# Router weights applied to the hidden activations, expert sums in PSUM, position scores added on VectorE

**Profiler page.** The page is one execution under the profiler, slowest core; times in us unless marked ns, Lnnn a source line. Parts: engine busy times, 40 slices in busy tenths (PEclk is TensorE's granted clock), DMA queues, the critical chain, the costliest instruction groups (busy, mean ns, idle before and its releaser), DMA issues.

```text
span 300.9 us, 6006 instructions; the slowest of 8 cores (294.0 to 300.9 us)
## 1 busy us (share of the span) xinstructions
PE 250.6 (83%) x1976; PEld 183.4 (61%) x1976; DVE 206.5 (69%) x546; ACT 142.7 (47%) x511; POOL 107.9 (36%) x155
## 2 busy tenths in 40 slices
PE   0519999989887949777768956999999999999994
PEld 0508676767765827353324624677767779788883
DVE  1433766898597595864415875467767899988886
ACT  2012777773575543547858776344443333221220
POOL 3319408533232566879344898200000020000000
PEclk9978999999999886957959998699999999999999
DMA  5999100000000966598966599103540000100001
GB/s 111 254 284 304 66 1 2 3 0 3 1 2 21 285 177 216 173 287 274 294 193 181 165 278 279 49 2 105 161 128 28 1 3 2 35 2 0 2 1 37
DMA packets 42782, 33.21 MB, mean 110 GB/s; under 512 B 2432, under 2 KB 41600, under 8 KB 42624
## 3 DMA queue, kind: packets, MB, share of 16 engines
q1 hardware_dynamic: 42320, 32.74, 37.1%
q10 hardware_dynamic: 432, 0.08, 0.1%
HBM read 21.28 MB, written 11.53 MB: 109 GB/s over the span
## 4 chain that ended last, share of the span: by engine, by line
PE 55%; DMA 17%; DVE 10%; ACT 7%; issue 5%; SPq 4%; POOL 1%; DVEq 0%; ACTq 0%
PE bank L875 12%; PE bank L896 12%; DMA rel_scratch<-rel_rows 7%; PE bank L716 7%; DMA rel_shifted<-rel_scratch 6%; DMA shape_constants<-in_fixed 4%; PE bank L801 4%; ACT probs L957 4%; PE bank L813 4%; PE bank L788 4%; PE bank L781 3%; DVE t L1225 2%; PE bank L743 2%; PE bank L828 2%; PE bank L769 1%
## 5 line engine op out<-in xcount | busy, mean ns | idle before, releaser
L957 ACT ACTIVATE probs<-bank,neg_max 128x128 f32<-128x128 f32 x160 | 56.3, 365 | 29.7 <-DVE neg_max L1148 18.0
L1225 DVE SCALAR_TENSOR_TENSOR t<-bank,gate,t 128x256 f32<-128x256 f32 x124 | 53.3, 478 | 12.1 <-PE bank L896 8.7
L896 PE MATMUL bank<-vals_hi,q_own 128*128 128x256 f16 x256 | 49.3, 274 | 1.2 <-DVE t L1225 0.7
L1009 ACT ACTIVATE q_own<-bank 128x512 f16<-128x512 f32 x32 | 19.1, 598 | 54.5 <-PE bank L896 40.4
L1148 DVE TENSOR_REDUCE neg_max<-bank 128x4 f32<-128x512 f32 x40 | 27.4, 686 | 21.4 <-PE bank L790 17.2
L636 POOL TENSOR_TENSOR var<-mean_var,eps 128x1 f32<-128x1 f32 x28 | 7.0, 249 | 82.5 <-DVE mean_var L1054 82.1
L896 PE MATMUL bank<-vals_lo,q_own 128*128 128x256 f16 x128 | 35.0, 274 | 0.0
L957 ACT ACTIVATION_READ_ACCUMULATOR probs<-bank,neg_max 128x1 f32 x160 | 32.6, 204 | 0.0
L896 PEld LDWEIGHTS bank<-vals_hi,q_own 128*128 128x128 f16 x256 | 25.3, 99 | 6.8 <-issue 2.7
L788 PE MATMUL bank<-rel_shifted,shape_constants 128*128 128x512 f32 x32 | 20.9, 740 | 10.2 <-DMA rel_shifted<-rel_scratch 10.2
L801 PE MATMUL bank<-shape_constants,probs 128*128 128x128 f32 x160 | 26.2, 288 | 2.8 <-ACT probs L957 1.5
(11 more groups left out here) (134 smaller groups left out, 472.0 us busy)
## 6 DMA issues: line engine op xcount, KB each, us to landing
rel_scratch<-rel_rows SPq DMA_DIRECT2D x16, 512.0 KB, 4.6
rel_shifted<-rel_scratch SPq DMA_DIRECT2D x16, 256.0 KB, 4.1
keys_staged<-in_keys SPq DMA_DIRECT2D x24, 128.0 KB, 3.7
vals_staged<-in_values SPq DMA_DIRECT2D x12, 256.0 KB, 4.4
qk_stack<-qk_scratch SPq DMA_DIRECT2D x4, 512.0 KB, 7.3
cross_weights<-in_cross_weights SPq DMA_DIRECT2D x2, 512.0 KB, 8.8
ragged_weights<-in_ragged_weights SPq DMA_DIRECT2D x1, 1024.0 KB, 14.3
relative_weights<-in_relative_weights SPq DMA_DIRECT2D x2, 512.0 KB, 10.2
```

The source lines that it names most:

```text
L896: ins = nc.tensor.matmul(banks[bank][:, t * D:(t + 1) * D], hT[q % 2][hp][:, j * width + t * P:j * width + (t + 1) * P], vals[vp][:, e, :] ...
L957: ins = nc.scalar.activation(pr[:, k % 2, i, :], score_part(k, i), ACT.Exp, bias=nmax[:, k % 2, i:i + 1], accum_out=sums[:, b, h:h + 1])
L1225: nc.vector.scalar_tensor_tensor(acc[:, b], part, own, acc[:, b], ALU.mult, ALU.add).then_inc(y_added, 1)
```

**Starting point.**

| | us |
|---|---|
| median of 3 runs (304.7 to 306.24) | 304.94 |
| the profiled execution's own time | 302.68 |
| its span, slowest core | 300.9 |
| TensorE busy | 250.6 (83%) |
| VectorE busy | 206.5 (69%) |
| ScalarE busy | 142.7 (47%) |
| GpSimd busy | 107.9 (36%) |

**Computes.**

```python
ac = jnp.einsum('bihd,bjhd->bhij', q, k)
bd_full = jnp.einsum('bihd,phd->bhip', q, p)
rel = jnp.arange(Ss)[:, None] - jnp.arange(Ss)[None, :] + (Ss - 1)
bd = bd_full[:, :, jnp.arange(Ss)[:, None], rel]
att = jax.nn.softmax((ac + bd) * scale, axis=-1)
attn_out = jnp.einsum('bhij,bjhd->bihd', att, v).reshape(Bs, Ss, Ds) @ wo
src = src + attn_out
x2 = _layernorm(src, ln2_g, ln2_b)
sel = jax.nn.sigmoid(x2 @ sel_w)
scores, idx = jax.lax.top_k(sel, K)                       # 4 of 32 experts
gate = (jax.nn.one_hot(idx, E, dtype=sel.dtype) * scores[..., None]).sum(-2)
h = jax.nn.relu(jnp.einsum('bsd,edh->bseh', x2, keys))    # all 32 experts, 128 wide
moe_out = jnp.einsum('bseh,ehd,bse->bsd', h, values, gate)
return src + moe_out
```

**Change tried.** Three things. (1) The router weights of each batch row are transposed on TensorE, stored to DRAM, and read back as tiles that hold four experts' weights on every partition (`fan`). VectorE applies the relu and the weight to a pair's hidden activations in one operation; ScalarE makes the high part from that result and GpSimd the low part. All experts' outputs of a group then accumulate in one PSUM bank, and VectorE adds the sum to the residual once per batch row. The rings of hidden parts are three deep instead of two. (2) The identity matmul is gone; VectorE adds the content scores in PSUM to the position scores in SBUF, and the maximum and the exponential read that sum. The load of the next position scores waits for the exponentials instead of the scores. (3) The scheduler has the new stages, other assumed durations, arrivals and latencies, and gives the squares and decayed sums a later place, so the order on every engine changes. The transposed inputs and projections share one PSUM bank throughout.

```diff
+FAN = 4
+FANS = E // FAN
+FAN_RING = 3
+HIDDEN_RING, GATED_RING = 3, 2
...
+SUMS_BANK, QK_BANK, SHARED_BANK, REL_BANK = 2, 3, 4, 6
...
-STAGE_HASTE = dict.fromkeys(WEIGHTS, -60000)
+STAGE_HASTE = dict.fromkeys(WEIGHTS, -60000) | dict.fromkeys(("square", "decayed", "decayed_copy"), 60000)
 PATIENCE, IDLE = 500, 10
-LATENCY = 170
+LATENCY, PE_LATENCY = 140, 220
 DMA_START, DMA_END = 650, 900
...
-FETCHES = dict(shape_constants=(8000, 550), context=(9000, 1460), table=(13500, 1460), ragged=(16000, 2920), relative_qk=(26000, 1460), relative_vo=(30000, 1460), router=(34000, 180))
-STAGE_START = 25000
+FETCHES = dict(shape_constants=(7000, 800), context=(8000, 1900), table=(9000, 1900), ragged=(10000, 3400), relative_qk=(22000, 1700), relative_vo=(26000, 1700), router=(30000, 300))
+STAGE_START = 16000
...
+            add("pe", "scores", n, u, 540 if rel else 650, ([("load", n, 0)] if rel else [("place", n, 0)]) + ([("exp" if DIRECT[user] else "shift", *unit(user))] if user >= 0 else [])
                 + ([("copy_pT", *unit(k - 1))] if not DIRECT[k] and k and DIRECT[k - 1] else []))
-            add("dve", "max", n, u, 600, [("scores", n, u)])
+            if rel:
+                add("dve", "shift", n, u, 600, [("scores", n, u), ("rel_load", n, u)])
+            add("dve", "max", n, u, 600, [("shift", n, u) if rel else ("scores", n, u)])
...
+        if CHUNK * c % FAN == 0:
+            f = FANS * group + CHUNK * c // FAN
+            add("sp", "gate_load", f, 0, 500, [("gate_store", last, 0), ("gated", (f - FAN_RING + 1) * FAN // CHUNK - 1, 0)], moves=1900)
         user = last_in_bank(hidden_bank, q)
-        first = [("hid_low", user, 0)] if user >= 0 else [("exp", *unit(unit_index(STEPS if q else LATE, 0) - 1))]
-        add("pe", "hidden", q, 0, 1300, [("split_low", c, 0), ("expert_low", last, 0)] + first)
-        add("act", "hid_high", q, 0, 500, [("hidden", q, 0), ("outputs", q - 2, 1)])
-        add("dve", "hid_low", q, 0, 600, [("hid_high", q, 0)])
+        first = [("gated", user, 0)] if user >= 0 else [("exp", *unit(unit_index(STEPS if q else LATE, 0) - 1))]
+        add("pe", "hidden", q, 0, 1310, [("split_low", c, 0), ("expert_low", last, 0)] + first)
+        add("dve", "gated", q, 0, 700, [("hidden", q, 0), ("gate_load", FANS * group + CHUNK * c // FAN, 0), ("hid_low", q - GATED_RING, 0)])
+        add("act", "hid_high", q, 0, 600, [("gated", q, 0), ("outputs", q - HIDDEN_RING, 1)])
+        add("pool", "hid_low", q, 0, 1180, [("hid_high", q, 0)])
         for i in range(CHUNK):
-            user = last_in_bank(output_bank, q, i)
-            first = [("added", user, i)] if user >= 0 else [("copy_pT", *unit(unit_index(LATE if q == 0 else STEPS, 0) - 1)), ("rel_copy", step(RELATIVE, B - 1) if q else -1, 7)]
-            add("pe", "outputs", q, i, 650, [("hid_low", q, 0), ("split_low", c, 1)] + first, takes=4 if q == i == 0 else None)
-            add("dve", "added", q, i, 760, [("outputs", q, i), ("choose", last, 0)])
+            first = [] if c or i else [("rel_copy", step(RELATIVE, B - 1), 7)] if group else [("copy_pT", *unit(unit_index(LATE, 0) - 1))]
+            add("pe", "outputs", q, i, 650, [("hid_low", q, 0), ("split_low", c, 1)] + first)
+        if c == CHUNKS - 1:
+            for b in range(group * GB, (group + 1) * GB):
+                add("dve", "finish", b, 0, 500, [("outputs", q, CHUNK - 1)])
 
 
     for key, (engine, ns, result, inputs, takes, frees) in stages.items():
@@ -305,7 +314,7 @@
 
...
-                        sp.wait_ge(scores_done, unit_index(step(RELATIVE, b - 1), u) + 1)
+                        sp.wait_ge(probs_ready, unit_index(step(RELATIVE, b - 1), u) + 1)
...
+                def store_gates(n):
+                    b = batch(n)
+                    sp.wait_ge(gT_copied, b + 1)
+                    sp.dma_start(gate_scratch[b // GB, :, b % GB * S:(b % GB + 1) * S], gateT[:, b]).then_inc(gate_stored[b // GB], 16)
+
+                def load_gates(f):
+
+                    group, part = f // FANS, f % FANS
+                    sp.wait_ge(gate_stored[group], 16 * GB)
+                    if f < FAN_RING:
+
+                        sp.wait_ge(o_done, step(CROSS, B - 1) + 1)
+                    wait(sp, h_gated, (f - FAN_RING + 1) * FAN // CHUNK)
+                    src = bass.AP(gate_scratch, (group * E + part * FAN) * GB * S, [[0, P], [1, FAN * GB * S]])
+                    sp.dma_start(fan[f % FAN_RING][:].rearrange("p e s -> p (e s)"), src).then_inc(fan_loaded[f % FAN_RING], 16)
...
+                def hidden_low(q):
+
+                    pool.wait_ge(h_hi, q + 1)
+                    hi, lo = hT[q % HIDDEN_RING]
+                    nc.gpsimd.tensor_tensor(lo[:], gated[q % GATED_RING][:], hi[:], ALU.subtract).then_inc(h_ready, 1)
...
-                    pe.wait_ge(rel_loaded[u], 16 * (b + 1))
-                    nc.tensor.matmul(banks[score_banks(k)[0]], m["ident"], bd[:, u].rearrange("p h s -> p (h s)"), start=True, stop=False)
                     for i, (r, t, p, h) in enumerate(members(n, u)):
-                        ins = nc.tensor.matmul(score_part(k, i), stack[half(p), b % STACKS, 0, r, t, :], stack[half(p), b % STACKS, 1, r, t, :], start=False, stop=i == 3)
+                        ins = nc.tensor.matmul(score_part(k, i), stack[half(p), b % STACKS, 0, r, t, :], stack[half(p), b % STACKS, 1, r, t, :], start=True, stop=True)
...
+                def gates_T(n):
+                    b = batch(n)
+                    pe.wait_ge(gates_ready, b + 1)
+                    take(SHARED_BANK, "gates")
+                    nc.tensor.matmul(psG, gate[:, b], m["ident"], start=True, stop=True).then_inc(gT_done, 1)
...
-                    e = CHUNK * (q % CHUNKS) + j
-                    bank, user = output_bank(q, j), last_in_bank(output_bank, q, j)
+
+                    group, c = q // CHUNKS, q % CHUNKS
+                    e, hidden_parts = CHUNK * c + j, hT[q % HIDDEN_RING]
                     pe.wait_ge(h_ready, q + 1)
-                    pe.wait_ge(lo_split, 2 * (q % CHUNKS) + 2)
-
-                    if user >= 0:
-                        pe.wait_ge(y_added, GB * (CHUNK * user + j + 1))
-                    elif bank in last_turn:
-                        take(bank, None)
-                    elif bank == REL_BANK:
-                        pe.wait_ge(rel_copied, 8 * B)
-                    else:
-                        copied(pe, unit_index(STEPS if q else LATE, 0) - 1)
+                    pe.wait_ge(lo_split, 2 * c + 2)
+                    if e == 0:
+
+                        if group:
+                            pe.wait_ge(rel_copied, 8 * B)
+                        else:
+                            copied(pe, unit_index(LATE, 0) - 1)
                     for t in range(GB):
                         for i, (hp, vp) in enumerate(passes):
-                            ins = nc.tensor.matmul(banks[bank][:, t * D:(t + 1) * D], hT[q % 2][hp][:, j * width + t * P:j * width + (t + 1) * P], vals[vp][:, e, :],
-                                                   start=(i == 0), stop=(i == len(passes) - 1))
+
+                            ins = nc.tensor.matmul(banks[sum_bank(group)][:, t * D:(t + 1) * D], hidden_parts[hp][:, j * width + t * P:j * width + (t + 1) * P], vals[vp][:, e, :],
+                                                   start=(e == t == i == 0), stop=(e == E - 1 and t == GB - 1 and i == len(passes) - 1), skip_group_check=True)
...
+                        own_scores = score_part(k, i) if DIRECT[k] else bd[:, u, i, :]
+                        ins = nc.scalar.activation(pr[:, k % 2, i, :], own_scores, ACT.Exp, bias=nmax[:, k % 2, i:i + 1], accum_out=sums[:, b, h:h + 1])
...
-                    act.wait_ge(h_done, q + 1)
-
-                    wait(act, y_done, CHUNK * (q - 1))
-                    nc.scalar.activation(hT[q % 2][0][:], banks[hidden_bank(q)], ACT.Relu).then_inc(h_hi, 1)
+                    act.wait_ge(h_gated, q + 1)
+
+                    wait(act, y_done, CHUNK * (q - HIDDEN_RING + 1))
+                    nc.scalar.activation(hT[q % HIDDEN_RING][0][:], gated[q % GATED_RING][:], ACT.Copy).then_inc(h_hi, 1)
...
+                def add_shifted(n, u):
+                    k, b = unit_index(n, u), batch(n)
+                    dve.wait_ge(scores_done, k + 1)
+                    dve.wait_ge(rel_loaded[u], 16 * (b + 1))
+                    nc.vector.tensor_tensor(bd[:, u], banks[score_banks(k)[0]].rearrange("p (h s) -> p h s", h=4), bd[:, u], ALU.add).then_inc(rel_summed, 1)
...
+                    if not DIRECT[k]:
+                        dve.wait_ge(rel_summed, k - FIRST_STACK + 1)
+                        nc.vector.tensor_reduce(nmax[:, k % 2], bd[:, u], AX, ALU.max, negate=True).then_inc(max_ready, 1)
+                        return
...
-                def hidden_low(q):
-                    dve.wait_ge(h_hi, q + 1)
```

(67 more changed lines are left out.)

140 lines of the change are left out of this document (72 added, 68 removed).

**Estimate beforehand.** The prediction took TensorE as the bound from 200 us, 20.00 of 20 us busy. Its terms, 7.4 + 3.4 + 3.5 + 2 - 5 = 11.3 us off 304.94, gave 293.5 us, range 282 to 301 us.

**Outcome.** Run time went down by 3.2%.

The kernel with the change takes 0.9675 of the time before (95% interval 0.9605 to 0.9744); on the 304.94 us of before that is 295.0 us. It was the slowest before (300.9 us) and needs 290.2 us now.

What follows compares the result with a forecast made beforehand.

Steps and rivals of the forecast that it cites:

- relief of TensorE and VectorE: Identity matmul gone behind 190 us (7.4 us) and ahead of it (3.4), VectorE's weighted sums gone from the chain (3.5): 14.3 us gain.
- loss on the router weight path: Transposing, storing and reading back router weights before a group's first pair: 4 us uncovered plus 1 us longer last hand-over.
- the new order gives perhaps 2 us: Between 40 and 100 us, where TensorE is busy 17 to 19 of 20 us, the new order gains perhaps 2 us.
- 7.4 us behind 190 us: Identity matmul's records between 180 and 240 us, less the 187 us piece, where TensorE has nothing to spare: minus 7.4 us.
- three pieces ahead of 190 us: Identity matmul pieces of 2.04, 1.10 and 2.05 us in the chain, replaced by VectorE adds of some 0.6 us: minus 3.4 us.
- The stalls on VectorE's weighted sums of the expert outputs: Four chain pieces of 0.82 to 0.89 us between 243 and 256 us end with the weighted sums: minus 3.5 us.
- Group 0 has time: Before group 0's first pair, its router weights can be transposed, stored and read back in time; no loss counted.
- 4 us uncovered: Group 1's router weights, ready at 257.9 us, need store and load of 2 to 4 us each; 4 us uncovered by group 0's pairs.
- The other side: VectorE waiting in order for position transfers and 8 MB of broadcasts hold up group 1's attention: 308 us; slower has chance 0.07.

**Why the time was right and the reasons were not.**

The prediction said 293.5 us (its terms give 293.6), and the kernel takes 295.0 us (0.9675 of 304.94). Its sum put 14.3 us of gain on relief of TensorE and VectorE, 2 us on the new build-time order and 5 us of loss on the router weight path. The runs put most of the gain on the order. That the sum came out close is luck: the order was priced 6.6 us too low, and the relief less the loss on the path 4.5 us too high.

**The main cause is the new order**, the scheduler's new assumed durations and the urgency of the decayed sums. Alone, on the unchanged computation, it takes 297.10 us (a single time) against 305.73 us: 8.6 us, of the 9.9 us of the whole change. With the two changes to the computation, but the scheduler's old entries, the time is 0.9844 of before, 4.8 us; the order on top of them is worth some 5 us more. They don't add: on top of the new order the VectorE add brings 2.8 us, the router weights alone cost 4.8 us, and both together bring nothing that the runs resolve.

**What the order does.** It moves the staging, the transfers of the experts' weights from DRAM. The fourth staging buffer of the expert weights is the context's tile. Before, TensorE made the last decayed sum from it at 95 us; now at 29 us. So the weights flow in from 30 us on, in a stretch in which the DMA engines had been idle (share 0.01 from 40 to 80 us), and not between 96 and 177 us, where on core 6 nearly half of the chain of waits is stores and loads of position scores (25% and 22% of it between 100 and 180 us). With the bytes of 12 of the 16 chunks cut to an eighth in the old order, and every other operation and wait kept, the time fell to 0.9763 (0.9667 to 0.9859) of before, 7.3 us: about what the order gives, within this interval. The Trainium skill's page "DMA: Bandwidth & Descriptors", section "Latency and other measured facts", says that a transfer's fixed cost falls with a lighter load on HBM; the direction agrees where those bytes were cut: the position stores land in 3.9 us instead of 4.5 (mean of the eight cores' medians), though the loads hardly land sooner (4.0 us instead of 4.1). No run separates load on HBM from load on the queue that both kinds share. And the step from there to the time stays open: in the full change these stores and loads take 4.7 and 4.6 us, longer than before, and the time is 9.9 us lower all the same. Neither half of the order does it by itself: the early sums with the old durations gave 0.9926 (the last cross attention update came 6 us later, at 85.2 us), and the new durations without the early sums gave 1.0002 (that update came 5 us sooner, at 74.2 us, and by the first hidden product nothing of it was left).

**The step that failed first: "the new order gives perhaps 2 us".** It was priced by where TensorE was idle ahead of 100 us. It ought to have been priced by what the order moves out of the stretch where transfers end the waits. The page of before had it: a DMA share of 0 tenths in eight of the 40 slices of the span, then 5 to 9 tenths in the next twelve.

**The relief of TensorE and VectorE was mis-sized: 14.3 us forecast, 9.3 us after the loss of 5, and 4.8 us measured.** The f32 matmul with the identity that put the position scores into PSUM was priced at 7.4 us behind 190 us. With the new order, the stretch between the first hidden and the last expert output product got 5.4 us shorter when it went. Of its three pieces ahead of 190 us, priced at 3.4 us, 1.3 us showed at the first hidden product. What the lower clock costs in microseconds wasn't measured by itself. The stalls on VectorE's weighted sums of the expert outputs (3.5 us) did go: no such piece is left in the chain.

**"Group 0 has time" for the router weights was wrong, and so was "4 us uncovered" at group 1.** (The experts run in two groups of two batch rows, and the router weights of a group must be stored to DRAM and read back first.) In the full change the store (4.46 us) and the load (6.91 us) of group 0's router weights stand in the chain, and the first output starts 20 us behind the first hidden product instead of 9. Where only the router weights changed, on the new order, TensorE worked 15.86 us of the 20 from 180 us on instead of 20, and the time was 4.8 us worse than with the new order alone. At group 1, TensorE is busy 19.53 and 20.00 us of the two stretches from 220 us on: pairs of group 0 cover the path but for half a us. What group 0's path costs the full change stays open: with it taken out the ratio was 0.9534 (0.9383 to 0.9685) against 0.9675 (0.9605 to 0.9744), and the last output started at the same 287.2 us.

**The other side**, 308 us by VectorE waiting in order for position transfers and by 8 MB of router weight broadcasts, did not come; behind 200 us VectorE has 11.35 us of work in 20. But the position transfers did get longer in the full change, 4.7 and 4.6 us instead of 4.5 and 4.1; what that cost is not known.

**What to carry to other kernels.**

When a build-time order changes, look for the stage in which transfers end the waits and ask what else is in its queue, and which buffer's release keeps it there: here a tile that was freed by the last of eight small matmuls held back 13 of 16 chunks of weights by 65 us. A part of a change that only permutes the work can outweigh the parts that remove some, and such parts don't add, so each needs a kernel of its own. Work removed from a stretch that waits for transfers can return little of what it was priced at (here 1.3 of 3.4 us), and TensorE's clock can be lower without it.

**What the runs showed of the hardware.**

- Staging transfers slowed the position stores that go through the same queue: with the bytes of the staging cut to an eighth, stores of 512 KB landed in 3.9 us instead of 4.5 us, the mean of the eight cores' medians (3.6 instead of 4.3 on one core, 4.3 instead of 4.6 on another). Loads of 256 KB hardly changed (4.0 instead of 4.1 us), which I had not expected.
- The router weights, stored and loaded as broadcasts, add 8.45 MB to the 33.21 MB of before; between 180 and 200 us the DMA share went from 0.44 to 0.82.
- The same group of f32 matmuls of 128x128 took 329 ns each before and 423 ns after on core 6 between 100 and 200 us, at mean granted clocks of 0.55 to 0.84 in the stretches of 20 us there, against 0.78 to 1.00.
- The four kernels that drop the 32 identity matmuls of 128x512 in f32 ran at a granted clock of 0.88 to 0.92, the six that keep them at 0.93 to 0.95 (median of the eight cores over a whole execution, and of each kernel's executions). In the same order of the work it fell from 0.95 to 0.92 when they alone went.
